# A relational graph network and a routed FFN on one core: one input of VectorE's tensor operations in PSUM, two banks for the linear step, another order at the layers' ends

**Profiler page.** How to read it: one execution, slowest core, us unless ns; L and a number is a source line. 1 busy time by engine, 2 the same in 40 slices (tenths; PEclk the granted TensorE clock), 3 DMA queues, 4 the chain that set the end, 5 groups by cost and what they waited for, 6 DMA issues and landing times.

```text
span 1103.4 us, 17073 instructions
## 1 busy us (share of the span) xinstructions
PE 704.3 (64%) x5881; PEld 491.8 (45%) x5881; DVE 607.7 (55%) x1580; ACT 296.3 (27%) x509; POOL 763.4 (69%) x769
## 2 busy tenths in 40 slices
PE   0137665676667666774476667656766677649996
PEld 0125444454445544453254445544544445425665
DVE  6645454544454444431455664656555655539786
ACT  5302321322122122221112232223222321236550
POOL 4577777777777777743777777777777777817450
PEclk9998777678666776676577666876787668769998
DMA  4653333333333333321333333333333333120001
GB/s 127 213 179 101 102 100 110 106 107 105 111 107 103 106 107 112 98 77 46 100 101 101 101 101 103 100 105 98 99 105 101 101 101 99 47 88 2 20 20 56
DMA packets 51561, 106.63 MB, mean 97 GB/s; under 512 B 11981, under 2 KB 30156, under 8 KB 51468
## 3 DMA queue, kind: packets, MB, share of 16 engines
q0 software_dynamic: 31968, 87.34, 27.5%
q1 hardware_dynamic: 17972, 16.60, 4.7%
q10 hardware_dynamic: 1528, 1.51, 0.4%
HBM read 97.72 MB, written 7.68 MB: 96 GB/s over the span
## 4 chain that ended last, share of the span: by engine, by line
POOL 37%; PE 27%; DMA 17%; issue 13%; DVE 4%; ACT 1%; SPq 1%; DVEq 0%; POOLq 0%; ACTq 0%
POOL ring L492 37%; PE plin L757 10%; DMA ring<-h,idx 8%; DMA ring<-lnx,idx 7%; PE pchunk L789 5%; PE pchunk L858 4%; PE plin L751 3%; PE pmisc L875 1%; PE plin L875 1%; PE pbase L875 1%; PE ptr L875 1%; PE plin L746 1%; DMA xs<-in_x 1%; DMA ring<-in_L_ffn_b 1%; DVE hf L921 0%
## 5 line engine op out<-in xcount | busy, mean ns | idle before, releaser
L789 PE MATMUL pchunk<-onehot,ring 128*128 128x96 f16 x2664 | 283.1, 244 | 328.4 <-DMA ring<-lnx,idx 170.2
L1071 DVE TENSOR_TENSOR agg<-agg,pchunk 128x192 f32 x666 | 235.8, 354 | 403.5 <-PE pchunk L789 384.8
L492 POOL DMA_INDIRECT ring<-h,idx x333 | 335.0, 1006 | 127.2 <-issue 85.6
L492 POOL DMA_INDIRECT ring<-lnx,idx x333 | 342.3, 1028 | 109.2 <-issue 85.7
L789 PEld LDWEIGHTS pchunk<-onehot,ring 128*128 128x128 f16 x2664 | 186.0, 116 | 444.8 <-DMA ring<-lnx,idx 221.3
L757 PE MATMUL plin<-W,stage 128*128 128x256 f16 (+1 forms) x1920 | 303.1, 304 | 0.0
L757 PEld LDWEIGHTS plin<-W,stage 128*128 128x128 f16 (+1 forms) x1920 | 198.0, 111 | 33.2
L562 ACT ACTIVATE selfT<-ptr 128x512 f16<-128x512 f32 (+1 forms) x40 | 23.5, 587 | 346.5 <-PE ptr L718 346.5
L1003 DVE TENSOR_TENSOR stage<-agg,stage 128x1024 f16<-128x1024 f32 (+1 forms) x80 | 96.8, 1212 | 24.3 <-ACT stage L569 24.1
L1047 DVE TENSOR_TENSOR onehot<-pattern,keyT 128x384 f16<-128x384 f32 x168 | 92.1, 550 | 0.4 <-issue 0.4
L576 ACT ACTIVATE agg<-small 128x2048 f32<-128x2048 f32 x36 | 69.0, 1918 | 75.9 <-DVE stage L1003 75.9
(11 more groups left out here) (154 smaller groups left out, 500.8 us busy)
## 6 DMA issues: line engine op xcount, KB each, us to landing
ring<-lnx,idx POOLq DMA_INDIRECT x333, 2.8
ring<-h,idx POOLq DMA_INDIRECT x333, 2.8
turned<-in_L_gnn_W SPq DMA_DIRECT2D x2, 2048.0 KB, 10.0
h<-h_rows SPq DMA_DIRECT2D x19, 128.0 KB
out_rows<-ring SPq DMA_DIRECT2D x19, 128.0 KB, 1.8
lnx<-ln_rows SPq DMA_DIRECT2D x2, 1024.0 KB
xs<-in_x ACTq DMA_DIRECT2D x2, 512.0 KB, 4.9
xs<-in_x SPq DMA_DIRECT2D x2, 512.0 KB, 8.9
```

What stands on the lines that cost most here:

```text
L492: eng.indirect_dma_start(out=gath[g % GR], out_offset=None, in_=table[L][:, :], in_offset=bass.IndirectOffsetOnAxis(ap=idx[:, c:c + 1], ax ...
L789: ins = eng.matmul(pchunk[g % SR][:, h * SC:(h + 1) * SC], gath[s][:, part * D + h * P:part * D + (h + 1) * P], hot, start=(part == 0), st ...
L1071: eng.tensor_tensor(to, to, pchunk[g % SR][:, 0:KT * SC].rearrange("p (h r n) -> p h r n", h=KT, r=R), ALU.add).then_inc(chunk_add, 1)
```

**Old kernel.**

- median of three runs: 1110.31 us
- profiled execution: 1105.19 us
- its span: 1103.4 us
- TensorE busy: 704.3 us (64%)
- VectorE busy: 607.7 us (55%)
- ScalarE busy: 296.3 us (27%)
- GpSimd busy: 763.4 us (69%)
- idle of TensorE before the chunk products: 328.4 us, most of it ended by a gather's landing
- chain that ended last: GpSimd 37%, TensorE 27%, DMA 17%, issue 13%, VectorE 4%, ScalarE 1%

**Computes.**

```python
def _rgcn_layer(x, W, self_w, b, src, dst, edge_type, num_nodes):
    xW = jnp.einsum('ni,rio->rno', x, W)          # 8 weights of 256 x 256
    msg = xW[edge_type, src]
    agg = jax.ops.segment_sum(msg, dst, num_segments=num_nodes)
    return agg + x @ self_w + b
h = jax.nn.relu(_rgcn_layer(x, W1, self_w1, b1, src, dst, edge_type, N_NODES))
out = _rgcn_layer(h, W2, self_w2, b2, src, dst, edge_type, N_NODES)
...
x = x + gnn(_layernorm(x))                        # gnn: the two layers above
x = x + ffn(_layernorm(x))                        # 2 of 8 experts, softmax routing, GELU, layer norm
```

**Change tried.** VectorE's `tensor_tensor` operations in the layers each read one input from PSUM. The constant `pattern` of the one-hot comparison lies in PSUM; for the split, the weight conversion and the low halves of the rows ScalarE writes an f32 copy of the source into PSUM: bank `phi` (512 columns, handed over and back once for each half of a split), or the upper half of the linear bank. The banks come from the chunk products (three instead of four) and from two seldom used ones. `plin` becomes two banks in turns. The steps of the splits, the clears and the weight conversion are placed anew: the last tile is split at step 333 instead of 339, and the clears of tiles 17 to 19 come after the layer's last rows. The additions of `beta` on GpSimd move into the FFN's groups.

```diff
-SR = 4
+SR = 3
-CONV = 3
-WC = NW // CONV
+WC = 2
+CONV = NW // WC
...
+SELFAT = [s - 1 for s in READY]
+SPLITAT = [s + 2 for s in READY[:-1]] + [NCH]
...
-    LINAT.append(max(READY[_t] + 4, LINAT[-1] + LIN_PIECES + 1 if LINAT else 0))
-SPLITAT = [s - 2 for s in LINAT]
-SELFAT = [s - 3 for s in LINAT]
+    LINAT.append(max(SPLITAT[_t] + 2, LINAT[-1] + LIN_PIECES + 1 if LINAT else 0))
+CLEARAT = [s + 3 for s in SPLITAT[:-3]] + [NCH + STEP for STEP in (60, 61, 62)]
...
-        plin = ctx.enter_context(nc.psum_tensor("plin", [P, 512], F32))
+        plin = [ctx.enter_context(nc.psum_tensor(f"plin{i}", [P, 512], F32)) for i in range(2)]
         ptr = ctx.enter_context(nc.psum_tensor("ptr", [P, 512], F32))
-        pbase = ...
-        pmisc = ...
+        ppat = ctx.enter_context(nc.psum_tensor("ppat", [P, 512], F32))
+        phi = ctx.enter_context(nc.psum_tensor("phi", [P, 512], F32))
+        pattern = ppat[:, 0:SC]
...
+            def take_phi(reader, value):                       # ScalarE
+                if phi_last[1] > 0:
+                    eng.wait_ge(phi_last[0], phi_last[1])
+                phi_last[:] = [reader, value]
             def convert_high(L, i):
...
+                take_phi(w_lo, CONV * L + i + 1)
+                eng.activation(phi[:, :].rearrange("p (k d) -> p k d", d=D), Wraw[:, k0:k1, :], ACT.Copy,
+                               scale=WSCALE).then_inc(phi_full, 1)
             def split_high(L, t, h):
                 eng.activation(stage[:, T % 2, 0, h * R:(h + 1) * R, 0:m], agg_tile(t, h, m),
                                ACT.Copy).then_inc(split_hi, 1)
+                if t < LAST:
+                    for j in range(2):
+                        take_phi(split_lo, 2 * (KT * T + h) + j + 1)
+                        eng.activation(phi[:, :].rearrange("p (r n) -> p r n", r=R // 2),
+                                       agg_tile(t, h, m)[:, R // 2 * j:R // 2 * (j + 1), :], ACT.Copy).then_inc(phi_full, 1)
             def relu_rows(t):
-                eng.activation(hf[0:m, t % 2, :], plin[0:m, 0:D], ACT.Relu, scale=1.0 / WSCALE).then_inc(h_f, 1)
+                eng.activation(acc[0:m, D:2 * D], acc[0:m, 0:D], ACT.Relu, scale=1.0 / WSCALE).then_inc(h_f, 1)
...
             def xf_high(t):
+                if t < NT - 2:
+                    eng.activation(plin[t % 2][0:m, D:2 * D], xfr[0:m, t, :], ACT.Copy).then_inc(xf_copy, 1)
...
             def products(L, t, k0, k1):                        # TensorE
-                acc = plin[0:m, 0:D]
+                acc = plin[b][0:m, 0:D]
-                                    eng.wait_ge(h_f, t)
...
-                                eng.wait_ge(tail, TAIL_N * (t - 1) + 1)
+                            if 2 <= T < NT + 2:
+                                eng.wait_ge(h_lo, T - 1)
+                            elif T >= NT + 2:
+                                eng.wait_ge(tail, TAIL_N * (t - 2) + 1)
+                                eng.wait_ge(xh_lo, t - 1)
...
             def convert_low(L, i):                             # VectorE
-                eng.scalar_tensor_tensor(out=W16[L][:, WC * i:WC * (i + 1), 1, :], in0=Wraw[:, WC * i:WC * (i + 1), :],
-                                         scalar=WSCALE, in1=W16[L][:, WC * i:WC * (i + 1), 0, :], op0=ALU.mult,
-                                         op1=ALU.subtract).then_inc(w_lo, 1)
+                eng.tensor_tensor(W16[L][:, k0:k1, 1, :], phi[:, :].rearrange("p (k d) -> p k d", d=D),
+                                  W16[L][:, k0:k1, 0, :], ALU.subtract).then_inc(w_lo, 1)
             def split_low(L, t, h):
-                eng.tensor_tensor(stage[:, T % 2, 1, h * R:(h + 1) * R, 0:m], agg_tile(t, h, m),
-                                  stage[:, T % 2, 0, h * R:(h + 1) * R, 0:m], ALU.subtract).then_inc(split_lo, 1)
+                for j in range(2):                             # the last tile stays as it was
+                    r0, r1 = h * R + R // 2 * j, h * R + R // 2 * (j + 1)
+                    phi_taken()
+                    eng.tensor_tensor(stage[:, T % 2, 1, r0:r1, :], phi[:, :].rearrange("p (r n) -> p r n", r=R // 2),
+                                      stage[:, T % 2, 0, r0:r1, :], ALU.subtract).then_inc(split_lo, 1)
```

More of the change, by code:

```diff
@@ L58 @@
 LIN_PIECES = 9
+LAST = NT - 1
 LIN_N = 2 + 3 * KT + 3 * NB
@@ L61 @@
 LB = [(0, 8), (8, 16), (16, 20)]
-CONV = 3
-WC = NW // CONV
+WC = 2
+CONV = NW // WC
+PH = P * R // 2
 GSEM = 6
@@ L83 @@
 FIRST = [min(c for c in range(NCH) if high(c) + WIN - 1 >= P * t) for t in range(NT)]
+SELFAT = [s - 1 for s in READY]
+SPLITAT = [s + 2 for s in READY[:-1]] + [NCH]
 LINAT = []
 for _t in range(NT):
-    LINAT.append(max(READY[_t] + 4, LINAT[-1] + LIN_PIECES + 1 if LINAT else 0))
-SPLITAT = [s - 2 for s in LINAT]
-SELFAT = [s - 3 for s in LINAT]
+    LINAT.append(max(SPLITAT[_t] + 2, LINAT[-1] + LIN_PIECES + 1 if LINAT else 0))
+CLEARAT = [s + 3 for s in SPLITAT[:-3]] + [NCH + STEP for STEP in (60, 61, 62)]
 ENDAT = [s + LIN_PIECES for s in LINAT]
 XFAT = [s + 23 for s in LINAT]
-STEPS = XFAT[-1] + 1
+STEPS = max(XFAT[-1], CLEARAT[-1]) + 1
+CONV1 = [8 + i for i in range(CONV)]
+CONV2 = [SPLITAT[3 + i // 3] + 6 + 3 * (i % 3) for i in range(CONV)]
+PTR_SELF = [(SELFAT[_t], "self", _t) for _t in range(NT)]
+PTR_BOTH = sorted(PTR_SELF + [(XFAT[_t], "xf", _t) for _t in range(NT)])
 def at(table, c):
@@ L98, in fast_self_use, with fast_earlier @@
 def fast_self_use(L, t):
-    return t if L == 0 else NT + max(2 * t - 1, 0)
+    return t if L == 0 else NT + PTR_BOTH.index((SELFAT[t], "self", t))
 def fast_xf_use(t):
-    return NT + min(2 * t + 2, 2 * NT - 1)
+    return NT + PTR_BOTH.index((XFAT[t], "xf", t))
+def fast_earlier(use):
+    earlier = [kind for _, kind, _ in PTR_BOTH[:max(use - NT, 0)]]
+    return min(use, NT) + earlier.count("self"), earlier.count("xf")
 def general_self_use(L, t):
@@ L111, in general_xf_use, with general_earlier @@
     return NT + 2 * t + 1
+def general_earlier(use):
+    both = max(use - NT, 0)
+    return min(use, NT) + (both + 1) // 2, both // 2
 def program(nc, x, src, dst, etype, gW, gS, gB, Wr, br, W1, b1, W2, b2, gamma, beta, out):
@@ L139, in program @@
         xh = sb("xh", [P, 2, 2 * D], F16)
-        hf = sb("hf", [P, 2, D])
+        ln_cols = sb("ln_cols", [P, 12 * NT])
         ident = sb("ident", [P, P])
         ident16 = sb("ident16", [P, P], F16)
-        pattern = sb("pattern", [P, SC])
         pattern_i = sb("pattern_i", [P, SC], I32)
@@ L165, in program @@
         pchunk = [ctx.enter_context(nc.psum_tensor(f"pchunk{i}", [P, 512], F32)) for i in range(SR)]
-        plin = ctx.enter_context(nc.psum_tensor("plin", [P, 512], F32))
+        plin = [ctx.enter_context(nc.psum_tensor(f"plin{i}", [P, 512], F32)) for i in range(2)]
         ptr = ctx.enter_context(nc.psum_tensor("ptr", [P, 512], F32))
-        pbase = ctx.enter_context(nc.psum_tensor("pbase", [P, 512], F32))
-        pmisc = ctx.enter_context(nc.psum_tensor("pmisc", [P, 512], F32))
+        ppat = ctx.enter_context(nc.psum_tensor("ppat", [P, 512], F32))
+        phi = ctx.enter_context(nc.psum_tensor("phi", [P, 512], F32))
+        pattern = ppat[:, 0:SC]
+        pbase = phi
+        banks4 = [*pchunk, ppat]
+        ybank = [*plin, ptr, phi]
         edges_in = [sem(f"edges_in{a}") for a in range(3)]
@@ L205, in program @@
         cleared = sem("cleared")
+        phi_full = sem("phi_full")
         split_hi = sem("split_hi")
@@ L216, in program @@
         tail = sem("tail")
+        xf_copy = sem("xf_copy")
         xh_hi = sem("xh_hi")
@@ L222, in program @@
         gen_key = sem("gen_key")
+        gen_pbase = sem("gen_pbase")
         gen_now = sem("gen_now")
@@ L517, in _ @@
             eng.wait_ge(ends_in, 32)
[L518 to L521, removed]
+            eng.wait_ge(tail, TAIL_N * NT)
             for q in range(FGROUPS):
@@ L528, in _ @@
                                       ALU.subtract).then_inc(low_ready, 1)
+                for t in range(4 * q, 4 * q + 4):
+                    m = rows_of(t)
+                    eng.tensor_tensor(xs[0:m, t, :], xs[0:m, t, :], bet[0:m, :], ALU.add).then_inc(beta_added, 1)
         @block.scalar
@@ L570, in split_high @@
                                ACT.Copy).then_inc(split_hi, 1)
+                if t < LAST:
[3 more added lines that the diff above has]
+                                       agg_tile(t, h, m)[:, R // 2 * j:R // 2 * (j + 1), :], ACT.Copy).then_inc(phi_full, 1)
             def clear(L, t):
                 T = L * NT + t
-                eng.wait_ge(split_lo, KT * (T + 1))
+                eng.wait_ge(split_hi, KT * (T + 1))
+                eng.wait_ge(split_lo, 2 * KT * (T + 1))
                 s = P * (t % RT)
@@ L610, in _ @@
                     for c in range(STEPS):
[L611 to L616, removed]
+                        if L == 0 and c in CONV1:
+                            convert_high(0, at(CONV1, c))
+                        if L == 0 and c in CONV2:
```

(90 more changed lines are left out.)

45 lines of the change are left out of this document (16 added, 29 removed).

**Estimate beforehand.** The prediction took GpSimd's gathers to set the pace in both layers. From 1110 us it took 38 us of gather excess and 8 us at the layers' ends, and added 1 us for copies: 1065 us, range 1052 to 1081.

**Effect.** Change in run time: -4.8%.

The changed kernel took 1055.23 us (median of four runs, 1054.14 to 1056.93) beside 1109.36 us for the kernel before on the same chips: a ratio of 0.952, 95% interval 0.949 to 0.955. That is 54 us less; the spans of the two profiled executions, 1103.4 and 1052.3 us, differ by 51.1 us.

What follows compares the result with a forecast made beforehand.

Steps and rivals of the forecast that it cites:

- What sets the pace: Both layers: GpSimd's gathers set the pace; TensorE waits for their data and VectorE for TensorE.
- What holds a gather: Gathers' means 1.028 and 1.006 us: excess over 0.95 us, about 45 us, stands where VectorE works on two SBUF inputs.
- 38 of the 45 us of excess: Gathers in both layers: one PSUM input frees 38 us of 45; folds and tiles' tail operations stay.
- 8 us at the layers' ends: Layer ends: two linear banks and an earlier split remove most of a 5.4 us gap, about 4 us per layer.
- 1 us for the copies into PSUM: Added ScalarE copies, some 96 us, mostly hidden by the ring of 16 gathers; 1 us charged.
- The way to slower: One-bank hand-over holds VectorE and TensorE until the ring is full; 96 us of copies show, 1160 us; slower: chance 0.05.

**Why the prediction was right, and where it missed.**

The kernel took 1055.2 us beside 1109.4 us before. The main cause is that GpSimd's gathers no longer wait for VectorE's operations on two SBUF inputs. With the change kept whole but for the sources, which were put back into SBUF, the kernel took 1094.2 us, so the place of one input is worth 39.0 us. The forecast was 1065 us with a range of 1052 to 1081.

**What sets the pace: right.** It was said that the gathers pace both layers. From first to last gather the layers took 442.5 and 435.2 us before, and 417.7 and 417.4 us after, which is 332 steps of 0.95 us of issue and 0.30 us between; at that pace nothing but the gathers' own issue is left.

**What holds a gather: right.** The excess of the gathers' mean over 0.95 us was put on VectorE's operations with two SBUF inputs. With the pattern of the one-hot comparison moved to PSUM alone, the kernel before fell from 1107.5 to 1097.0 us. With the split alone back in SBUF, the changed kernel rose from 1055.2 to 1076.3 us. What the forecast did not see is the rule inside: overlap does not matter, only the start. Before, the 156 gathers that began during such an operation held 43.0 of 43.9 us of excess over 0.951 us. Those that began 0.04 us or more into it waited for the time left to its end less 0.12 us. The 128 gathers that began before one, and then overlapped it, lost 0.2 us together.

The Trainium skill, SBUF — State Buffer, section "Who interferes with whom", says that a VectorE instruction with two SBUF inputs contends with a GpSimd instruction that reads SBUF, and one with at most one SBUF input, outside the 2-port modes, does not. The traces agree: 43.0 us of excess over 156 gathers with two SBUF inputs, 0.5 us over 142 gathers with one in PSUM. The same page, section "SBUF: two separate sides", of the Trainium skill has whichever starts first keep the pair for its whole instruction, while the other blocks. Where VectorE starts first, these traces agree. Where the gather starts first, they do not: a subtraction begun 0.23 us into a gather of 0.96 us took its usual 0.68 us. VectorE was held only where the two starts lay within about 0.04 us of each other, and then by at most 0.075 us.

**38 of the 45 us of excess: too low.** This term was mis-sized. Seven us were left for the folds of `agg` (additions that close its ring) and the operations of the tiles' tails, as they keep two SBUF inputs. The gathers' busy time fell by 42.7 us (from 342.3 and 335.0 to 317.4 and 317.2 us); what is left of the 45 us is that a free gather takes 0.953 and not 0.95 us. There are only 8 folds of 0.34 us: before, three gathers began in one and lost 0.1 us together, and after none did. The tails' operations on one column cost nothing that shows. With the sources put back, the excess over 0.951 us rose from 1.3 to 41.8 us and the kernel's time by 39.0 us.

**8 us at the layers' ends: right size, cause right in layer 1 and in the main wrong in layer 0.** The step said that the last tile's late split and the single linear bank cost 5.4 us at layer 0's end, and that two banks and an earlier split would give about 4 us in each layer. The ends became 6.2 and 3.7 us shorter, and putting the old ends back in whole cost the changed kernel 8.2 us. In layer 1 the old split step and the waits of one bank alone made the end 3.0 us longer (28.7 us), most of its 3.7 us. In layer 0 they made it only 1.4 us longer (22.2 us), and the kernel took 1057.0 us, 1.8 us more. The other 6.5 us came when ScalarE's clears stood in their old place too (1063.5 us). Layer 0's gap, put at 5.4 us, held a clear of 1.9 us ahead of the ReLU that the next tile waited for, and the clear waited for VectorE's part of the split; together they made the gap 2.9 us longer (4.9 instead of 2.0 us). And the gap had a second price that the chain shows only as longer products: TensorE's granted clock in the last tile was 0.69 after it and 1.00 without it, 9.2 against about 6.4 us for the same tile. In layer 1 the gap of 5.5 us had no such price, the clock stayed at 1.00. Neither the clears' place nor the clock stood in the forecast.

**1 us for the copies into PSUM: too much.** ScalarE's busy time rose by 104 us (296.3 to 400.3) and VectorE waited 58.6 us for the copies, but none of it reached the gathers: the gather stages stand at 1.257 us a gather with three chunk banks. The way to slower, 96 us of copies shown in full, did not come about. That the ring of 16 gathers hid the copies is argued; no run varied it.

The sum of the parts: 42.6 us in the two gather stages and 9.9 us at the ends, less 1.2 us behind the routing's reduction, and 0.2 us ahead of the first gather, are the 51.1 us between the profiled spans. The medians differ by 54 us; the other 3 us are no more than the spread of the runs before (1105.65 to 1110.42 us). Left open are those 1.2 us. The gather stages of the kernel with its sources in SBUF were 2.6 us shorter than before, 2.1 of them by a smaller excess (41.8 against 43.9 us); which starts fell into an operation differed, and that is not resolved further.

**What to carry to other kernels.**

Where GpSimd issues the work that sets the pace, look at its shortest and longest instruction beside the mean: a median of 953 ns with a longest of 2,505 ns was a wait inside the instruction, and the other engines' rows at its start named what it waited for. Part of it went for nothing: a constant placed in PSUM once gave 10.5 us. The rest was bought off with time on an idle engine: ScalarE became 104 us busier, and the place of all the sources gave 39 us of the kernel. At a stage's end, any work of a helper engine that stands ahead of the step TensorE waits for costs its own length and then, where the granted clock falls in the gap as it did in layer 0 and not in layer 1, the slower products behind it.

**What the runs showed of the hardware.**

- A gather's issue (0.95 us) was held only if it started 0.04 us or more into a VectorE operation with two large SBUF inputs, and then by the operation's remaining time less 0.12 us (136 of 137 gathers). The 128 gathers that started ahead of the operation lost 0.2 us together, and seven that started within its first 0.036 us lost nothing, while the operation took up to 0.075 us longer. That the gather needs what the two share only near its start is argued from this, not shown.
- Half-sized operations did not help. With 512-column subtractions on two SBUF inputs the gathers' means were 1.023 and 1.005 us, with 1,024-column ones 1.028 and 1.006 us.
- Reading one input from PSUM cost VectorE nothing: the one-hot comparison took 551 ns (median) with its pattern in SBUF and 550 ns in PSUM, the 512-column subtraction 0.69 us either way.
- TensorE's clock fell in some gaps at a layer's end and not in others. In layer 0, gaps of 4.8 to 4.9 us with 1.6 us of work and 3.2 to 3.4 us of idle time in one piece were followed by a mean granted clock of 0.67 to 0.69. After a gap of 2.0 us, and in the changed kernel where there was none, it was 1.00. In layer 1, a gap of 5.5 us with 1.9 us of work and its idle time in two pieces (1.7 and 2.3 us) was followed by 1.00 too. Which of these differences decides was not tested.
